# Attention on TensorE, one step at a time or two: scores, values and ones regrouped

## The diff under test

The main loop of attention goes by pairs of steps: scores of two steps, values of two, ones of both. The ones have 64 columns and stand at the same places of the array as the values; every step now has its own two matmuls of ones, and the sums come out already spread over 64 partitions, so the fp32 matmul between blocks goes and the reciprocal reads the SBUF copy. The exponential's wait on its buffer counts single steps. The output bias is no longer spread by two fp32 matmuls in the front but loaded by a DMA after attention. The first four column groups of the first queries are placed between the transposes of units 0 and 1.

```diff
-    ones_bf = sb("ones_bf", [128, 32], BF16)
+    ones_bf = sb("ones_bf", [128, 64], BF16)
...
         wait_all(e, at_end)
+        e.dma_start(out=obc[:, :], in_=bass.AP(out_b, 0, [[0, 128], [1, D]])).then_inc(d_obc, 16)
...
             if n >= NPT:
-                s.wait_ge(p_den, (n - NPT) // 2 + 1)
+                s.wait_ge(p_den, n - NPT + 1)
...
-            v.wait_ge(p_sum, blk + 1)
-            v.reciprocal(recs[:, :], pSum[:, 0:QTS]).then_inc(v_rcp, 1)
+            v.wait_ge(v_den, blk + 1)
+            v.reciprocal(recs[:, :], denb[:, :]).then_inc(v_rcp, 1)
...
         def halo_rows():
-            t.wait_ge(d_small, SMALL)
-            t.wait_ge(v_const, 1)
-            t.matmul(pG[:, 0:512], ones_row_f[:, :], ob_row[:, 0:512], start=True, stop=True).then_inc(p_obc, 1)
-            t.matmul(pH[:, 0:512], ones_row_f[:, :], ob_row[:, 512:1024], start=True, stop=True).then_inc(p_obc, 1)
             t.wait_ge(a_hn, 1)
...
                 turn(0)
                 halo_rows()
+                queries(0, range(4))
                 turn(1)
-                queries(0)
+                queries(0, range(4, G))
...
         def exp_sums(n):
             blk, kc = divmod(n, KVG)
-            if kc == 1 and blk >= 1:
+            if kc == 0 and blk >= 1:
                 t.wait_ge(v_den, blk)
-            for quad in range(4):
-                m, hd = n - 1 + quad % 2, quad // 2
-                ins = t.matmul(pDen[quad * 32:quad * 32 + 32, 0:QTS], ones_bf[:, :],
-                               PTW[m % NPT][:, hd * 512:hd * 512 + QTS],
-                               start=(kc == 1), stop=(kc == KVG - 1))
+            for hd in range(2):
+                ins = t.matmul(pDen[hd * 64:hd * 64 + 64, 0:QTS], ones_bf[:, :],
+                               PTW[n % NPT][:, hd * 512:hd * 512 + QTS],
+                               start=(kc == 0), stop=(kc == KVG - 1))
             ins.then_inc(p_den, 1)
...
-        for n in range(NBLK * KVG):
-            if n + 2 < NBLK * KVG:
-                scores(n + 2)
+        for n in range(0, NBLK * KVG, 2):
+            for k in (n + 2, n + 3):
+                if k < NBLK * KVG:
+                    scores(k)
             values(n)
-            if n % 2 == 1:
-                exp_sums(n)
-            if n % KVG == 2 and n > KVG:
-                spread(n // KVG - 1)
+            values(n + 1)
+            exp_sums(n)
+            exp_sums(n + 1)
...
-        spread(NBLK - 1)
```

More of the change, by code:

```diff
@@ L109, in build_nc @@
     cw_sb = sb("cw_sb", [128, 3 * G], F32)
-    ones_bf = sb("ones_bf", [128, 32], BF16)
-    half_f = sb("half_f", [128, 128], F32)
-    ones_row_f = sb("ones_row_f", [1, 128], F32)
+    ones_bf = sb("ones_bf", [128, 64], BF16)
     ones_sq = sb("ones_sq", [128, 128], F32)
@@ L140, in build_nc @@
     scope_f.close()
-    xh, ob_row = xbuf[2][0:NOWN, 0:D], xbuf[2][0:1, D:2 * D]
+    xh = xbuf[2][0:NOWN, 0:D]
     hT = sb("hT", [128, FG * QTS], BF16)
@@ L187, in build_nc @@
     d_x0, d_halo = sems("d_x0", NB), sem("d_halo")
-    v_const, p_obc, v_obc = sem("v_const"), sem("p_obc"), sem("v_obc")
+    v_const, d_obc = sem("v_const"), sem("d_obc")
     v_hst, v_hag, a_hln, a_hrs, v_hnm, a_hn, p_ht, v_halo = (
@@ L204, in build_nc @@
     d_kv, d_q0, d_kv0 = sems("d_kv", 2), sem("d_q0"), sems("d_kv0", NGR)
-    p_qk, a_e, p_av, p_den, p_sum = (sem(n) for n in ("p_qk", "a_e", "p_av", "p_den", "p_sum"))
+    p_qk, a_e, p_av, p_den = (sem(n) for n in ("p_qk", "a_e", "p_av", "p_den"))
     v_raw, v_den, v_rcp, v_num, v_att = (sem(n) for n in ("v_raw", "v_den", "v_rcp", "v_num", "v_att"))
@@ L215, in build_nc @@
     g_xo, p_out, v_base, p_dn, v_y = (sem(n) for n in ("g_xo", "p_out", "v_base", "p_dn", "v_y"))
-    SMALL = 7 * 16
+    SMALL = 6 * 16
     def n_slot(n, slot, of=2):
@@ L231, in build_nc @@
                  + [(d_vst[i], 16 * n_slot(2 * NGR, i, 3)) for i in range(3)])
-    at_end = [(p_av, NBLK * KVG), (p_den, NBLK * KVG // 2), (v_att, NBLK), (p_sum, NBLK), (v_tern, NTERN)]
+    at_end = [(p_av, NBLK * KVG), (p_den, NBLK * KVG), (v_att, NBLK), (v_tern, NTERN)]
     w_pair = (wupT_in, wdnT_in)
@@ L250, in sp_program @@
         e.dma_start(out=xh, in_=x_halo[:, :]).then_inc(d_halo, 16)
-        for vec, t in ((out_b, ob_row), (conv_w, cw_sb), (conv_b, cb_sb), (q_b, qb_sb), (k_b, kb_sb), (v_b, vb_sb)):
+        for vec, t in ((conv_w, cw_sb), (conv_b, cb_sb), (q_b, qb_sb), (k_b, kb_sb), (v_b, vb_sb)):
             e.dma_start(out=t[:, :], in_=vec[:, :]).then_inc(d_small, 16)
@@ L265, in sp_program @@
                 e.wait_ge(a_hn, 1)
-                e.wait_ge(p_obc, 2)
             else:
@@ L390, in pool_program @@
                 e.wait_ge(d_xo2[j], 16 * (u + 1))
+                if u == 0:
+                    e.wait_ge(d_obc, 16)
                 e.tensor_tensor(xo[j][:, :], xo[j][:, :], obc[:, :], ALU.add).then_inc(g_xo, 1)
@@ L543, in dve_program @@
         v.memset(ones_bf[:, :], 1.0)
[L544 to L547, removed]
         v.memset(ones_bsq[:, :], 1.0)
@@ L637, in dve_program @@
         v.tensor_copy(halo_t[:, :], pT[0][:, 0:G * NOWN]).then_inc(v_halo, 1)
[L638 to L641, removed]
         for a in range(NB):
@@ L713, in norm @@
             v.tensor_copy(rawb[:, :], pNum[blk % 2][:, 0:QTS]).then_inc(v_raw, 1)
-            v.wait_ge(p_den, (blk + 1) * KVG // 2)
-            if blk >= 1:
-                v.wait_ge(p_sum, blk)
+            v.wait_ge(p_den, (blk + 1) * KVG)
             v.tensor_copy(denb[:, :], pDen[:, 0:QTS]).then_inc(v_den, 1)
-            v.wait_ge(p_sum, blk + 1)
-            v.reciprocal(recs[:, :], pSum[:, 0:QTS]).then_inc(v_rcp, 1)
+            v.wait_ge(v_den, blk + 1)
+            v.reciprocal(recs[:, :], denb[:, :]).then_inc(v_rcp, 1)
             v.wait_ge(v_rcp, blk + 1)
@@ L849, in free_acc, with queries @@
                 t.wait_ge(a_acc, r - 5)
-            elif r == 0:
-                t.wait_ge(v_obc, 1)
-        def queries(u):
+        def queries(u, cols=range(G)):
             n, ul = divmod(u, 2)
             t.wait_ge(v_ev, NB * (u + 1))
-            for og in range(G):
+            for og in cols:
                 if u == 0 and og % 4 == 0:
@@ L958, in threshold @@
             t.wait_ge(v_asum, wi + 1)
-            t.wait_ge(v_rcp, blk)
+            t.wait_ge(v_b1, NOWN)
             t.matmul(pSum[:, 0:1], ones_sq[:, :], asum[:, NTERN + wi:NTERN + wi + 1],
@@ L964, in spread_r1 @@
             t.wait_ge(v_dg, u + 1)
-            t.wait_ge(v_rcp, blk)
+            if u >= 1:
+                t.wait_ge(v_b1, u)
             for j in range(NB):
```

## The program it belongs to

```python
xn = layernorm(x)                                   # x: [2, 8192, 1024]
q  = xn @ q_w.T + q_b                               # 16 heads of 64
xd = conv1d(xn, conv_w, stride 2, one group per channel) + conv_b
k, v = xd @ k_w.T + k_b, xd @ v_w.T + v_b           # 4096 keys and values
att = softmax((q @ k.T) * scale)                    # scale = 1/8
attn = (att @ v) @ out_w.T + out_b
ffn  = ternary_linear(gelu(ternary_linear(xn, w_up)), w_down)   # inputs scaled by their rms
return x + attn + ffn
```

## The kernel as it stood

| | before |
|---|---|
| time, median of 3 runs (lowest to highest) | 1899.04 us (1896.38 to 1902.08) |
| profiled execution: its own time | 1903.98 us |
| its span on the slowest core | 1902.4 us |
| TensorE matmul busy | 1770.5 us (93%) |
| ScalarE busy | 1264.0 us (66%) |
| VectorE busy | 871.6 us (46%) |
| chain that ended last, share by engine | PE 72%, ACT 13%, issue 6%, DVE 4%, DMA 3% |

### One profiled run, no edit

One profiled execution on the slowest core, in us unless ns is written; L12 is line 12 of the kernel. 1 busy time (PEld: TensorE's weight loads), 2 busy tenths in 40 slices (PEclk: granted clock), 3 DMA queues, 4 the chain that ended last, 5 costly groups with the idle time before them and its releaser, 6 DMA issues.

```text
span 1902.4 us, 30816 instructions; the slowest of 8 cores (1883.1 to 1902.4 us)
## 1 busy us (share of the span) xinstructions
PE 1770.5 (93%) x10400; PEld 689.4 (36%) x10400; DVE 871.6 (46%) x1039; ACT 1264.0 (66%) x1500; POOL 102.1 (5%) x105
## 2 busy tenths in 40 slices
PE   3699999998889999999999999999999999999998
PEld 2344444432222322223222222222244444444443
DVE  5675877304235343332534444453565182471641
ACT  2565766468889999999999999999941030120210
POOL 1010112100000000000000000000020010200200
PEclk9888899999999999999999999999999999999999
DMA  9964451343142251422423224222240210201101
GB/s 234 248 227 144 156 189 56 125 153 111 45 117 81 61 158 51 125 67 66 140 72 113 76 68 123 90 65 70 68 89 1 78 34 23 89 1 55 35 1 45
DMA packets 85471, 178.23 MB, mean 94 GB/s; under 512 B 37957, under 2 KB 53317, under 8 KB 82506
## 3 DMA queue, kind: packets, MB, share of 16 engines
q1 hardware_dynamic: 68986, 138.51, 24.4%
q0 software_dynamic: 12112, 33.56, 6.3%
q10 hardware_dynamic: 4224, 4.19, 0.7%
HBM read 151.08 MB, written 33.55 MB: 97 GB/s over the span
## 4 chain that ended last, share of the span: by engine, by line
PE 72%; ACT 13%; issue 6%; DVE 4%; DMA 3%; SPq 1%; ACTq 0%; DVEq 0%; POOLq 0%
PE pw L929 12%; ACT owT_sb L530 12%; PE pw L1047 12%; PE pw L1019 12%; PE pw L940 11%; PE pw L952 6%; PE pw L889 5%; PE pw L875 5%; PE pw L1030 3%; PE pw L863 2%; PE pw L979 2%; DMA twb<-wupT 2%; PE pt L843 2%; DVE stat L569 1%; DMA xbuf<-x_rot 1%
## 5 line engine op out<-in xcount | busy, mean ns | idle before, releaser
L530 ACT ACTIVATE owT_sb<-pw 128x1024 bf16<-128x1024 f32 x1024 | 947.1, 1058 | 37.4 <-PE pw L931 36.0
L929 PE MATMUL pw<-owT_sb,hT 64*128 64x512 bf16 x1024 | 390.0, 381 | 56.1 <-ACT owT_sb L530 8.7
L940 PE MATMUL pw<-owT_sb,hT 128*64 128x512 bf16 x1024 | 413.7, 404 | 0.4 <-ACT owT_sb L530 0.4
L942 PE MATMUL pw<-owT_sb,hT 128*64 128x512 bf16 x1024 | 413.7, 404 | 0.0
L931 PE MATMUL pw<-owT_sb,hT 64*128 64x512 bf16 x1024 | 397.0, 388 | 0.0
L1019 PE MATMUL pw<-xf,wup 128*128 128x512 bf16 x1024 | 221.7, 379 | 0.0
L1047 PE MATMUL pw<-wdn,hT 128*128 128x512 fp8e4 x1024 | 221.7, 379 | 0.0
L952 PE MATMUL pw<-owT_sb,ones_bf 128*32 128x512 bf16 x2048 | 205.0, 390 | 11.9 <-DVE denb L717 11.8
L929 PEld LDWEIGHTS pw<-owT_sb,hT 64*128 64x128 bf16 x1024 | 94.4, 92 | 326.9 <-issue 326.5
L940 PEld LDWEIGHTS pw<-owT_sb,hT 128*64 128x64 bf16 x1024 | 108.7, 106 | 233.4 <-issue 233.4
L536 ACT ACTIVATE hT<-pw 128x512 bf16<-128x512 f32 x128 | 76.1, 598 | 135.3 <-PE pw L1019 135.3
(11 more groups left out here) (98 smaller groups left out, 1550.7 us busy)
## 6 DMA issues: line engine op xcount, KB each, us to landing
twb<-wupT SPq DMA_DIRECT2D x64, 512.0 KB, 4.0
twb<-wdnT SPq DMA_DIRECT2D x64, 512.0 KB, 4.3
xbuf<-x_rot SPq DMA_DIRECT2D x15, 2048.0 KB, 12.5
kt_sc<-kst POOLq DMA_DIRECT2D x16, 512.0 KB, 4.0
vp_sc<-vst POOLq DMA_DIRECT2D x16, 512.0 KB, 3.8
xo<-x_rot SPq DMA_DIRECT2D x16, 512.0 KB, 3.8
y<-xo POOLq DMA_DIRECT2D x16, 512.0 KB, 2.9
hT<-kt_sc SPq DMA_DIRECT2D x7, 1024.0 KB, 5.8
```

Source lines behind the costliest of these rows:

```text
L530: s.activation(PTW[n % NPT][:, :], pW[n % 2][:, :], AF.Exp, bias=0.0, scale=SCALE).then_inc(a_e, 1)
L929: t.matmul(pW[n % 2][:, 0:QTS], k_tile[0:64, kc * 128:(kc + 1) * 128], q_tile[0:64, col:col + QTS], start=True, stop=True)
L940: t.matmul(pNum[blk % 2][0:64, 0:QTS], v_tile[:, kc * 128:kc * 128 + 64], PTW[n % NPT][:, 0:QTS], start=(kc == 0), stop=(kc == KVG - 1))
L942: t.matmul(pNum[blk % 2][64:128, 0:QTS], v_tile[:, kc * 128 + 64:kc * 128 + 128], PTW[n % NPT][:, 512:512 + QTS], start=(kc == 0), stop=(k ...
```

## A guess before measuring

The prediction took ScalarE to set attention's pace, with the scores-to-scores chain lengthened by the change. Sum: 1899 + 67 (chain) - 37 (matmul between blocks) - 4 (start) = 1925 us, range 1868 to 1980.

## Measured

The edit cost 2.0% of the run time.

The changed kernel takes 1936.4 us against 1899.0 us before: the ratio is 1.0196, with a 95% interval of 1.0175 to 1.0216, so it is slower by about 2%.

A forecast was written before the change was run, and what follows sets the result against it.

The forecast's parts named there:

- The chain as forecast: Attention loop: scores to next scores grows by 0.3 us, 0.04 to spare, closing over two pairs: 0.13 us per pair, 67 us.
- Repeated shapes at 0.22 us: TensorE in attention: matmuls repeating one shape take 0.22 us each; if no weight load were hidden, time near 1985 us.
- The credit for the matmul between blocks: Between attention blocks: the fp32 spreading matmul starves ScalarE once per block; removing it wins the whole idle time, 37 us.
- The start: Front of the kernel: two bias matmuls of about 2.07 us go, worth some 4 us, as first queries fill a wait.

## Afterwards

### Why the prediction was right: a shorter TensorE and a longer chain

**The main cause.** With the steps in pairs, TensorE does two value passes and two passes of ones between the scores that wait for ScalarE and the scores that ScalarE needs next. That distance grew from 0.99 to 1.31 us, and a pair from 1.83 us (two exponentials, ScalarE full) to 1.97 us. Over 512 pairs that is about 69 us. The granted clock of TensorE in this stage is 0.99 of full in both kernels (450 to 1350 us), so it has no part in this. Three runs that change what stands between the two scores show the cause. With one value pass moved ahead of the second scores, every matmul kept, the distance was 1.09 us, a pair took 1.86 us and the kernel about 1890 us. With the steps taken singly, again every matmul kept, two steps took 1.83 us again and the kernel 1897.6 us, not 1936.4; a wait at the end of each block, told below, kept it from falling further. With the ones of every second step left out, the distance was 1.10 us, a pair took 1.86 us again and the kernel 1883.1 us, although TensorE had a whole pass less to do than with the value pass moved.

**The chain as forecast.** The prediction gave the chain 0.3 us more, 0.04 us of it to spare, and half of the rest per pair, since the chain closes over two pairs: 0.13 us per pair, 67 us. Measured: 1.31 us, 1.97 us per pair, about 69 us. This term was right, and so was its mechanism: with one value pass moved ahead the distance was 0.22 us shorter, and two pairs took 3.72 us in place of 3.94, the same 0.22 us less. Take off the whole 0.32 us and 3.62 us are left, 0.05 under the 3.67 us of four exponentials: that is what the kernel before had to spare.

**Repeated shapes at 0.22 us.** The prediction took equal shapes to follow each other without the cost of a weight load: right. Had no load been hidden, it put the distance near 1.6 us and the time near 1985; had the changes of shape cost nothing, 1.1 us and 1870. In the changed kernel the second value pass started 0.24 us after the first and the ones 0.22 us after that, while scores to values still takes 0.32 us. The weights of the second value pass were loaded from 770.41 us, while the first, started at 770.38, was still running. The Trainium skill, in TensorEngine Tiling (Array Packing), Key Properties, says that a change of the tiling mode drains TensorE. The trace shows that a change costs time, about 0.1 us each; whether a drain is the reason no run here tests. TensorE's busy time fell by 61 us with the grouping, which bought nothing, because TensorE's total was not what set the pair.

**The credit for the matmul between blocks.** The prediction took the fp32 spreading matmul between blocks for the cause of all of ScalarE's idle time and gave back the whole 37 us. This term was too large. On cores 0 to 3 attention took 988.1 us before, of which 512 pairs of 1.833 us are 938.5, so about 50 us were lost at block ends and the like; after, 1030.8 less 512 pairs of 1.967 us (1007.1) leaves 24 us. About 26 us came back, not 37.

The starts of the blocks' first scores tell where. In the last 26 of the 32 blocks the loss fell from 0.90 to 0.11 us each, 20 us together. In the first six it fell only from 27 to 21 us. The trace before had it already: of the 36.0 us that exponentials waited for scores, 20.1 lie before 602 us, within these six blocks. There, before and after, the ones wait for VectorE's copy of the old denominators, and VectorE, which takes its work in order, itself waits for matmuls that prepare the feed-forward, once in each of four of these blocks. Two lines of the table of waits after (us in total, times, longest us) show both:

```profile
DVE bcf1a L728 <- PE pw L952: 80.9, 4, 20.9
...
PE pw L936 <- DVE denb L707: 15.1, 4, 5.7
```

Before, the ones waited 11.8 us in 5 waits. That VectorE's four long waits are what makes its copies late is read from the order of its work; no run removed them.

How much the wait for the copy depends on where the ones stand was shown by the singly taken steps. When a block's first ones came right after its first values they waited 37.2 us in 31 blocks, the last 26 blocks lost 0.86 us each, and the gain from the missing fp32 matmul was gone (1897.6 us). With these ones put off by one step there were 5 waits, 0.14 us lost per block, and the kernel took 1874.3 us.

**The start.** The prediction gave back 4 us for the two bias matmuls. This term measured about nothing. On cores 0 to 3 the first statistics of the second unit do start sooner, at 25.1 to 25.6 us instead of 29.6 to 30.1. But by the ninth unit's statistics the lead is gone (151.9 to 153.3 us before, 151.0 to 153.3 after), and the first scores start at 386.9 us in the median, before and after. Over all eight cores the medians are 391.2 and 386.0 us. In the profile before, however, cores 4 to 7 had a granted clock of 0.81 to 0.85 from 100 to 250 us, against 0.94 to 0.97 on cores 0 to 3 and 0.93 to 0.95 on all cores after, so those 5 us can't be put down to the change. What used up the lead isn't shown; no run changed the start alone.

**The end.** About 2 us came back where none were forecast. Before, the last block's fp32 matmul stood ahead of the feed-forward, whose first matmul started 3.2 us after the last value matmuls (1388.37 to 1391.53 us); after, it started 0.8 us behind them (1423.23 to 1424.00 us).

**The sum.** 69 for the chain, less 26 at the block ends, nothing at the start and less 2 at the end give 41; on cores 0 to 3, 40 us were measured, and 37 us on the slowest core. Forecast: 26. The chain was right, and the forecast fell short because both credits were too large, by 11 and by 4 us.

### What to carry to other kernels

Between two engines that hand buffers to each other, find the shortest loop: the instruction that waits for a buffer, all that its engine does next in order, and the instruction that the other engine waits for. Grouping equal work can make the engine's total smaller and that loop longer; here TensorE worked 61 us less and the kernel took 37 us more. Group only what does not stand on the loop, and when a wait is taken away, look for the next one behind it: a copy that was hidden for one order of instructions stood open in the next. Before crediting an engine's whole idle time to one cause, look where in the stage that idle time lies: here more than half of it lay in six of 32 blocks. And compare a stage only between cores whose clock was alike in it.

### What the runs showed of the hardware

Passes of half-array tiles in the same shape followed each other every 0.21 to 0.24 us, their weight loads hidden, and four matmuls of ones with 64 columns (two passes) held the engine for 0.53 us (770.84 to 771.37), against 0.33 us for four with 32 columns in one pass before. An exponential over 128x1024 is recorded with 1.02 us when it stands apart and, when the next follows at once, every 0.92 us, with 1.07 us (the kernel before) to 1.14 us (steps taken singly): the mean length fell while the stage grew longer.
